# Local attention context computed with tokens on partitions instead of head channels on partitions

### What is the reference?

```python
xn = _layernorm(x, axis=-1)
# local attention, per batch: 4 windows of 64 tokens (stride 128), 16 heads of 16
aw = jnp.einsum('bwqhd,bwkhd->bwhqk', qw, kw) * scale
ap = jax.nn.softmax(aw, axis=-1)
ctx = jnp.einsum('bwhqk,bwkhd->bwqhd', ap, vw)
...
out = jnp.concatenate([gctx, local], axis=1)
attn = out @ Wo + bo
# feed-forward on the same xn: shared SwiGLU (256 -> 1024 -> 256) and 16 routed experts, top 2
x = x + attn + shared_out + routed_out
```

### Which lines change?

The context matmul swaps its operands: the probabilities (`PT`, 128x64) become stationary and the values (`VB`) move, so the context comes out with the 64 tokens of a window on partitions. `VB` gets two more columns per pair of heads that hold ones over each half of the partitions, so the softmax sums arrive as two more columns of the same matmul, once per head and token. VectorE takes a reciprocal of 128x32 and multiplies two blocks of 128x256 with it broadcast, into rows (`c_rows`); TensorE transposes these rows in four 128x128 pieces in the next slot; ScalarE and VectorE make the high and low f16 halves from the transposed result in PSUM, also in that next slot.

```diff
-        VB = area(5632, TB, 8, 32)
-        cT = [area(6656 + x * 256, KD, TB, WIN, dt=F16) for x in range(2)]
-        cTf = area(7168, KD, TB * WIN)
+        VS = 2 * HD + 2
+        VB = area(5632, TB, 8, VS)
+        cT = [area(6720 + x * 256, KD, TB, WIN, dt=F16) for x in range(2)]
+        c_rows = area(0, 2, D)
+        c_rec = area(7232, 2, 8, 2)
...
+            def values_zeroed():
+                nc.gpsimd.memset(VB[:, :, :, 0:2 * HD], 0.0)
+
+            def ones_beside_values():
+                half = ob.rearrange("p (o d) -> p o d", d=HD)[:, :, 0]
+                return nc.gpsimd.tensor_copy(VB[:, :, :, 2 * HD:].rearrange("p w j o -> p (w j) o"), half.unsqueeze(1).to_broadcast([P, TB * 8, 2]))
...
             def context_high(b):
-                act.wait_ge(s["ctx_made"], b + 1)
-                ev.activation(cT[0].rearrange("p m w q -> p (m w q)"), cTf.rearrange("p m q -> p (m q)"), ACT.Identity).then_inc(s["ctx_high"], 1)
+                act.wait_ge(s["ctxT_full"], b + 1)
+                ev.activation(cT[0].rearrange("p m w q -> p (m w q)"), ps[:, 3, :], ACT.Identity).then_inc(s["ctx_high"], 1)
...
+                b = attn_at(n, 4)
+                if b is not None:
                     context_high(b)
-                b = next_in_part(attn_at(n, 4))
+                b = next_in_part(b)
                 if b is not None:
                     values_out(b, zeroed)
...
             def context_out(b):
                 dve.wait_ge(s["ctx_full"], b + 1)
-                c = cTf.rearrange("p m q -> p (m q)")
-                link(v.reciprocal(c, ps[:, 2, :]))
-                v.tensor_tensor(c, ps[:, 3, :], c, ALU.mult).then_inc(s["ctx_made"], 1)
+                blocks = ps[:, 2:4, 0:8 * VS].rearrange("p h (j d) -> p h j d", d=VS)
+                link(v.reciprocal(c_rec, blocks[:, :, :, 2 * HD:]))
+                for h in range(2):
+                    i = v.tensor_tensor(c_rows[:, h].rearrange("p (j o d) -> p j o d", j=8, o=2),
+                                        blocks[:, h, :, 0:2 * HD].rearrange("p j (o d) -> p j o d", o=2),
+                                        c_rec[:, h].unsqueeze(3).to_broadcast([P, 8, 2, HD]), ALU.mult)
+                i.then_inc(s["ctx_made"], 1)
+
+            def context_low(b):
                 dve.wait_ge(s["ctx_high"], b + 1)
-                v.tensor_tensor(cT[1].rearrange("p m w q -> p (m w q)"), c, cT[0].rearrange("p m w q -> p (m w q)"),
+                v.tensor_tensor(cT[1].rearrange("p m w q -> p (m w q)"), ps[:, 3, :], cT[0].rearrange("p m w q -> p (m w q)"),
                                 ALU.subtract).then_inc(s["ctx_low"], 1)
...
                 b = attn_at(n, 4)
                 if b is not None:
+                    context_low(b)
                     attention_out(b)
...
             def context(b):
                 pe.wait_ge(s["pT_act"], 2 * b + 2)
                 pe.wait_ge(s["pT_dve"], 2 * b + 2)
+                for w2 in range(0, TB, 2):
+                    for m in range(KD):
+                        for g in range(4):
+                            for w in (w2, w2 + 1):
+                                i = mm(ps[64 * (w % 2):64 * (w % 2) + 64, 2 + w2 // 2, (4 * m + g) * VS:(4 * m + g + 1) * VS],
+                                       PT[:, w2 + m, g, (w % 2) * WIN:(w % 2 + 1) * WIN], VB[:, w, 4 * m + g, :], start=True, stop=True)
+                i.then_inc(s["ctx_full"], 1)
+
+            def context_transposed(b):
+                pe.wait_ge(s["ctx_made"], b + 1)
                 for m in range(KD):
-                    for w in range(TB):
-                        for g in range(4):
-                            mm(ps[32 * g:32 * g + 32, 3, (m * TB + w) * WIN:(m * TB + w + 1) * WIN],
-                               VB[:, w, 4 * m + g, :], PT[:, (w // 2) * 2 + m, g, (w % 2) * WIN:(w % 2 + 1) * WIN],
-                               start=True, stop=True)
-                for j in range(4):
-                    for g in range(4):
-                        at_ = ((j % 2) * TB + 2 * (j // 2)) * WIN
-                        i = mm(ps[32 * g:32 * g + 32, 2, at_:at_ + P], ob, PT[:, j, g, :], start=True, stop=True)
-                i.then_inc(s["ctx_full"], 1)
+                    for h in range(2):
+                        i = nc.tensor.transpose(ps[:, 3, (m * 2 + h) * P:(m * 2 + h + 1) * P], c_rows[:, h, m * P:(m + 1) * P], ident)
+                i.then_inc(s["ctxT_full"], 1)
...
                 b = attn_at(n, 4)
                 if b is not None:
+                    context_transposed(b)
                     if next_in_part(b) is not None:
-                        pe.wait_ge(s["ctx_made"], b + 1)
                         values(b + 1)
                     attention_out(b)
```

More of the change, by code:

```diff
@@ L243, in moe_layer @@
             "q_full k_full v_full q_taken k_taken v_taken s_full s_taken s_exp pT_full pT_act pT_dve "
-            "ctx_full ctx_made ctx_high ctx_low out_full out_taken "
+            "ctx_full ctx_made ctxT_full ctx_high ctx_low out_full out_taken "
             "router_full router_taken scores_ready chosen_ready prefix_full prefix_kept slots_ready route table_ready "
@@ L452, in _ @@
         def _(pool):
+            def values_zeroed():
[3 more added lines that the diff above has]
+                return nc.gpsimd.tensor_copy(VB[:, :, :, 2 * HD:].rearrange("p w j o -> p (w j) o"), half.unsqueeze(1).to_broadcast([P, TB * 8, 2]))
             nc.gpsimd.memset(ones[:, :], 1.0).then_inc(s["ones_ready"], 1)
             nc.gpsimd.memset(zero[:, :], 0.0).then_inc(s["ones_ready"], 1)
-            nc.gpsimd.memset(VB, 0.0)
+            values_zeroed()
             nc.gpsimd.memset(gb[:, :], 0.0)
-            nc.gpsimd.memset(arena[:, PTZ:PTZ + 1024], 0.0).then_inc(s["pads_ready"], 1)
+            nc.gpsimd.memset(arena[:, PTZ:PTZ + 1024], 0.0)
             def spread(b):
@@ L477, in _ @@
             pool.wait_ge(s["consts_in"], 32)
+            ones_beside_values().then_inc(s["pads_ready"], 1)
             spread(0)
@@ L518, in _ @@
                                             in_=ys[r % 4][:, j, :], in_offset=None).then_inc(y_sent[r % 4], 16)
-            nc.gpsimd.memset(VB, 0.0).then_inc(s["pads_ready"], 1)
+            values_zeroed()
+            ones_beside_values().then_inc(s["pads_ready"], 1)
             for i, b in enumerate(BASES):
```

### What did one profiled run look like?

One profiled execution on the slowest core, in us unless ns is written; L12 is line 12 of the kernel. 1 busy time (PEld: TensorE's weight loads), 2 busy tenths in 40 slices (PEclk: granted clock), 3 DMA queues, 4 the chain that ended last, 5 costly groups with the idle time before them and its releaser, 6 DMA issues.

```text
span 648.5 us, 16207 instructions
## 1 busy us (share of the span) xinstructions
PE 558.2 (86%) x6513; PEld 437.9 (68%) x6514; DVE 406.4 (63%) x643; ACT 328.9 (51%) x565; POOL 247.1 (38%) x212
## 2 busy tenths in 40 slices
PE   1486997989879983969987799999999999989996
PEld 1264886877668763857875366666666667878875
DVE  5675875799997784667887343343334332788762
ACT  2555866473354541246764255555555556535541
POOL 4026373210047713774010034444444444399100
PEclk9988996998999998898997899999999999999999
DMA  8789933650315448989240145544554426994401
GB/s 289 267 267 331 234 61 65 180 212 1 115 36 197 153 139 309 382 321 208 66 124 8 49 108 125 126 117 118 124 127 112 123 73 209 352 290 107 108 14 34
DMA packets 119818, 101.85 MB, mean 157 GB/s; under 512 B 72904, under 2 KB 108880, under 8 KB 119760
## 3 DMA queue, kind: packets, MB, share of 16 engines
q1 hardware_dynamic: 99008, 70.96, 39.6%
q0 software_dynamic: 6944, 19.02, 8.2%
q10 hardware_dynamic: 13808, 11.03, 5.8%
HBM read 48.77 MB, written 38.05 MB: 134 GB/s over the span
## 4 chain that ended last, share of the span: by engine, by line
PE 62%; DVE 17%; ACT 6%; DMA 5%; issue 5%; SPq 2%; POOL 1%; DVEq 0%; ACTq 0%
PE ps L1503 16%; PE ps L1335 15%; PE ps L1351 8%; PE ps L1524 8%; DVE arena L802 3%; PE ps L1512 3%; DMA arena<-in_L_ffn_shared_w_dram 2%; PE ps L1259 2%; PE ps L1217 2%; DVE work L854 2%; DMA arena<-in_routed_w_dram 2%; ACT arena L656 2%; PE ps L1248 2%; DVE arena L821 2%; DMA plus_shared<-work 1%
## 5 line engine op out<-in xcount | busy, mean ns | idle before, releaser
L1335 PE MATMUL ps<-xn_T,shared_w_high 128*128 128x256 f16 x1024 | 171.6, 282 | 4.7 <-ACT work L594 3.5
L1351 PE MATMUL ps<-shared_w_high,work 128*128 128x256 f16 x512 | 82.1, 285 | 42.2 <-DVE work L865 22.7
L1335 PEld LDWEIGHTS ps<-xn_T,shared_w_high 128*128 128x128 f16 x1024 | 102.9, 101 | 21.2 <-ACT work L594 4.1
L1503 PE MATMUL ps<-arena,work 128*128 x480 | 111.8, 383 | 4.5 <-issue 3.0
L1335 PE MATMUL ps<-xn_T,shared_w_low 128*128 128x256 f16 x512 | 101.9, 282 | 0.0
L1154 DVE SCALAR_TENSOR_TENSOR work<-ps,w_derived,work 128x256 f32<-128x256 f32 x80 | 38.6, 484 | 100.3 <-ACT work L712 100.3
L1351 PEld LDWEIGHTS ps<-shared_w_high,work 128*128 128x128 f16 x512 | 48.9, 102 | 57.7 <-DVE work L865 25.0
L1503 PEld LDWEIGHTS ps<-arena,work 128*128 128x128 f16 x480 | 47.3, 98 | 53.8 <-issue 6.6
L594 ACT ACTIVATE work<-ps,w_inv 128x512 f32<-128x512 f32 x64 | 44.0, 687 | 66.4 <-PE ps L1335 65.7
L849 DVE SCALAR_TENSOR_TENSOR work<-ps,w_derived,work 128x512 f32<-128x512 f32 x64 | 47.8, 746 | 43.3 <-PE ps L1335 24.5
L503 POOL DMA_INDIRECT rows_by_slot<-arena,slots x64 | 64.4, 1006 | 26.6 <-issue 19.1
(11 more groups left out here) (230 smaller groups left out, 883.3 us busy)
## 6 DMA issues: line engine op xcount, KB each, us to landing
arena<-in_routed_w_dram SPq DMA_DIRECT2D x29, 768.0 KB, 7.1
rows_by_slot<-zeros ACTq DMA_DIRECT2D x1, 10400.0 KB, 43.0
arena<-routed_by_token SPq DMA_DIRECT2D x16, 512.0 KB, 8.7
arena<-in_x_by_place_dram SPq DMA_DIRECT2D x8, 512.0 KB, 8.4
work<-in_x_by_place_dram SPq DMA_DIRECT2D x8, 512.0 KB, 3.8
plus_shared<-work SPq DMA_DIRECT2D x8, 512.0 KB, 4.0
arena<-plus_shared SPq DMA_DIRECT2D x6, 512.0 KB, 7.3
out_dram<-arena SPq DMA_DIRECT2D x18, 128.0 KB
```

The source lines that it names most:

```text
L1335: i = mm(ps[:, bank, jc * 256:(jc + 1) * 256], w12[w][:, i2, k, c * P:(c + 1) * P], xT[:, x, k, at_:at_ + 256], start=(j == 0 and k == 0), ...
L1351: i = mm(ps[:, 7, t * D:(t + 1) * D], s_hh[x][u % 2][:, at_:at_ + P], w3[w][:, 2 * j2 + jc, :], start=(j2 == 0 and j == 0 and jc == 0 and ...
L1503: i = mm(ps[:, j, :], r_xT[q][:, x, k, j * P:(j + 1) * P], weights_at(experts[j], w * EXPERT + k * 2 * RH, 2 * RH), start=(n == 0 and k == ...
```

### How fast was the old version?

| | before |
|---|---|
| time, median of 3 | 645.9 us |
| profiled execution: time / span | 650.36 / 648.5 us |
| TensorE (PE) busy | 558.2 us, 86% |
| VectorE (DVE) busy | 406.4 us, 63% |
| ScalarE (ACT) busy | 328.9 us, 51% |
| chain that ended last, by engine | PE 62%, DVE 17%, ACT 6%, DMA 5%, issue 5% |
| mean granted clock of TensorE | 0.958 of full speed |

### Faster or slower?

New time over old: 1.009, so slower.

The kernel after the change took 653.78 us, the median of 5 runs (651.24 to 654.07), beside 645.69 us (645.29 to 647.51) before: a ratio of 1.009, with a 95% interval of 1.0068 to 1.0112. It is 0.9% slower, 5.8 us by the ratio and 8.1 us by the medians, where 641 us was forecast.

What follows compares the result with a forecast made beforehand. The prediction took TensorE to set the pace in each batch's context and VectorE's queue while tokens are routed. It summed 2 + 3 + 1 - 1 = 5 us faster, 641.0 us, range 636.0 to 646.5.

Steps and rivals of the forecast that it cites:

- 2 us gained by TensorE: Context of each batch: TensorE does 0.3 us less per batch, about 2.4 us over eight, of which 2 us reach the end.
- 4 us gained by VectorE: Shorter reciprocal: 3 us, counted once on the chain, plus 1 us from TensorE's shrinking waits for low halves and values.
- 1 us lost where the halves stand uncovered: Batches 4 and 7, without successor: transposes, high and low halves stand in a row with no values matmuls; 1 us lost.
- the low half is covered: Context halves: only batches 4 and 7 were taken to lack values matmuls covering them, for a loss of 1 us.
- TensorE gains: Context set: 64 records at 18 ns, 1.15 us, plus 0.44 us of transposes: 1.6 us for 1.9 per batch.
- The rival: New context records cost 30 ns or more, wide weight loads not overlapping, VectorE's gain absorbed by DMA: 650 us; slower 0.12.

### Why was the prediction wrong?

**The main cause.** The change is 0.9% slower because it moved the high and low halves of the context into the next slot, behind work of VectorE that waits for DMA, while its two other effects cancel: the shorter reciprocal wins about what TensorE's added work loses. Two runs show it. The changed kernel with five maxima of the routed weights moved one slot later, so that they no longer stood ahead of the low half, ran as fast as the kernel before (ratio 0.9996, 0.9967 to 1.0025) instead of at 1.009 (1.0068 to 1.0112), which is from a session of its own. The kernel before with a short reciprocal (most of the normalisation left out) and idle transposes on TensorE, somewhat more work than the change adds, but with the halves in their old place, also ran as fast as before (0.9984, 0.9944 to 1.0025). Both put the price of the new place at 0.9 to 1.1%, 6 to 7 us; by the intervals each of these is uncertain by 2 to 3 us (an estimate). The same move of the maxima in the kernel before made it 0.35% slower, so it is no gain by itself.

**The forecast's sum, term by term.** It had 2 us gained by TensorE, 4 us gained by VectorE, and 1 us lost where the halves stand uncovered: 5 us faster. The runs put in their place 5 to 9 us lost by TensorE, 7.5 us gained by VectorE, and 6 to 7 us lost by the halves. The first of these is an estimate from idle transposes, scaled from their 0.69 us per batch to the 0.53 us of the change: 12.2 us was their price in the kernel before, and 6.9 us, the difference of the ratios, with the short reciprocal in place. Two terms failed, one with the wrong sign and one too small by 5 to 6 us, and the third was too small in the direction that would have helped.

**The step that failed first: the low half is covered.** The forecast looked for a longer wait only in batches 4 and 7, where no value matmuls follow, and counted 1 us. These two waits came out at 2.1 and 1.4 us, beside 1.6 us each before: 0.4 us in all, an even smaller matter. The waits came in batches 0, 1 and 2, where the value matmuls (1.46 us) were taken to cover the halves: 0.7, 4.8 and 0.8 us in the trace. The forecast didn't ask what stands ahead of the low half in VectorE's queue. In the longest case that was two maxima, 1.8 us each, behind a 6.4 us wait for weights from DMA, and two operations of the gated product. The trace of before showed it: its low half of batch 1 ended at 124.1 us, and VectorE then waited 1.80 us for the same kind of transfer. TensorE's wait for the low half rose from 3.1 to 9.8 us in all, and after the longest the granted clock was 0.50 (1.2 GHz), which made the next 1.45 us of matmuls last 2.7 us.

By the Trainium skill, "TensorE: Matmul & The Clock Gate", in its table of the clock states, TensorE's array runs at 2.4 GHz while busy and at half of that after it has idled. The trace agrees: 1.00 from 120 to 124 us, idle from 124.8 to 129.6 us, then 0.50 from 128 to 132 us.

**The step that failed with it: TensorE gains.** The forecast took 18 ns for a record of the new set, 1.15 us for 64 of them, and so a gain of 0.3 us per batch. It measured 31 ns and 1.99 us; with the transposes (0.44 us, as forecast) TensorE does 0.53 us more per batch, 4.2 us more over eight instead of 2.4 us less. With 17 instead of 34 moving columns the set still took 1.98 us, so the narrower moving side brings nothing. The row to go by was the projection of the values, f16 with a full-height 64-wide stationary operand, at 30 ns; the forecast named it and then leaned on the 16 ns of 32-wide operands. Whether the time is that of loading the weights or a fixed distance between such matmuls wasn't told apart.

By the Trainium skill, "TensorE: Matmul & The Clock Gate", section "LDWEIGHTS", a weight load takes time by the columns of the stationary operand and not by its rows. The rows here agree in the proportion for the columns, all at a height of 128: 16 ns a record at 32 columns and 31 ns at 64. That the height makes no difference, no run here shows.

**What TensorE's time is worth.** The forecast let TensorE's microseconds reach the end nearly one for one (2 of 2.4 us). In the kernel before, 5.5 us of idle transposes cost about 12 us, and with the short reciprocal in place the same transposes cost 7 us by the ratios and 9 us by the medians (649.78 for 640.87). The loss isn't spread evenly: in both pairs of traces most of it arises between batches 3 and 5, where the routed experts stand and two of the eight added sets. Its cause is open.

**What VectorE's time is worth.** The forecast counted one reciprocal on the chain of waits, 3 us, and 4 us in all. The chain of the kernel before holds three of them, at 161, 232 and 625 us, 10.0 us together, and the shorter reciprocal alone in the kernel before brought 7.5 us (640.87 for 648.39), of the 24 us that it takes off VectorE.

**The rival.** The case named for the other side, records of 30 ns and 650 us, had the right price for a record (31 ns) but the wrong account: it took VectorE's gain to be lost in DMA. That gain was there, and TensorE's added work used it up; the move of the halves made the loss.

Open: why added TensorE work costs more than its length. The halves put back into the context's own slot of the changed kernel, on VectorE behind the gated product, weren't tried.

### What carries over to other kernels?

Before moving a short operation to a later slot, read the queue of its engine at the new place: what stands ahead of it, and what those operations wait for. Here an operation of 0.7 us behind a reduction that waited for DMA held its consumer for 4.8 us, and TensorE paid again in clock. Price narrow matmuls by a row with the same stationary width and height before counting moving columns; swapping operands to halve the moving side saved nothing here. Count on the whole chain how often an operation stands there, not in one stretch of it.

### What did the runs show of the hardware?

- A VectorE reciprocal of f32 from PSUM took 3.36 us for 128x512 and 0.36 us for 128x32, about 6.3 ns for each further element of a partition, where a multiply of 128x512 took 0.69 us.
- A full-height matmul record with a 64-wide f32 stationary operand took 31 ns whether 34 or 17 columns moved.
- Transposes that nothing waited for, 0.69 us per batch and 5.5 us over eight, made a kernel whose TensorE is busy 86% of its span 12 us longer, most of it in a stretch that holds two of the eight sets.
